# Writing and reading only the needed pair blocks, a three-tile last lookup with a 61st gather, and rearranged waits in a recommendation tower

### What does this kernel compute?

```python
e = jnp.stack([tbl_0[ids[:, 0]], ..., tbl_26[ids[:, 26]]], axis=1)     # (512, 27, 128)
interactions = jnp.einsum('bnd,bmd->bnm', e, e)
i, j = jnp.triu_indices(27, k=1)
z = interactions[:, i, j]                                              # (512, 351)
h = jnp.concatenate([z, dense_ctx], axis=1)                            # 351 + 16
h = jnp.maximum(h @ W_top1 + b_top1, 0.0)                              # 512 wide
h = jnp.maximum(h @ W_top2 + b_top2, 0.0)                              # 256 wide
y = h @ W_top3
```

### Which lines change?

Of each tile's products only the blocks of pairs that are read are written, in more and smaller DMAs with two semaphores, so a chunk is read once its own block is there. The twelfth pick makes three tiles (384 columns), and the fourth tile of that feature comes from a 61st gather. The scratch write of GpSimd comes after each quad among the first 21 gathers, and then ahead of gathers 21, 25, ..., 41, where it also waits for a one-hot matrix. Quad 9 moves ahead of tile 0's products, and quads 10 and 11 between the two units of tile 1. The ids of the first pick come in two halves on two queues. The first layer waits for PSUM banks one by one, and the warm-up of TensorE has 14 matmuls, not 10.

```diff
+    def quad(t, q):
+        return QUADS[q] + [FG] if t == T - 1 and q == NQ - 1 else QUADS[q]
+    def looked_up(k):
+        return B - P if k == FP - 1 else B
...
-    WARM_UP = 10
+    WARM_UP = 14
...
-    DENSE_FROM = 10
+    SHORT = CH.count(min(CH))
+    HELD = range(21, 21 + 4 * (FP - SHORT), 4)
...
-        def write_blocks(eng, t, s):
-            src = gram[s:P:S, t % 2, s, :, :].rearrange("q (b j) g -> q b (j g)", b=NB)
-            eng.dma_start(blocks[t, :, s, :, :].rearrange("b q x -> q b x"), src).then_inc(blocks_out[t], 16)
+        def write_last_block(eng, t, s):
+            last_i = (H - 1) * GI + J
+            eng.dma_start(blocks[t, NB - 1, s, 0:last_i, :],
+                          gram[s:S * last_i:S, t % 2, s, WIDTH * (NB - 1):F, :].rearrange("q j g -> q (j g)")
+                          ).then_inc(last_block_out[t], 16)
+        def write_other_blocks(eng, t, s, first, end):
+            src = gram[S * first + s:S * end:S, t % 2, s, 0:WIDTH * (NB - 1), :]
+            eng.dma_start(blocks[t, 0:NB - 1, s, first:end, :].rearrange("b q x -> q b x"),
+                          src.rearrange("q (b j) g -> q b (j g)", b=NB - 1)).then_inc(other_blocks_out[t], 16)
...
-        steps = units(0) + [("write", 0)] + quads(9, 10) + units(1) + [("write", 1)] + quads(10, 12) + [("read", 0)]
+        steps = quads(9, 10) + units(0) + [("write", 0), ("unit", U)] + quads(10, 12) + [("unit", U + 1), ("read", 0), ("write", 1)]
...
-                for x, f in enumerate(QUADS[q]):
+                for x, f in enumerate(quad(t, q)):
+                    if number in HELD:
+                        pool.wait_ge(hot_ready, 2 * (SHORT + HELD.index(number) + 1))
+                        pauses = write_scratch(pauses)
                     pool.indirect_dma_start(
...
-                    if n < DENSE_FROM and x == len(QUADS[q]) - 1:
-                        if pauses:
-                            pool.wait_ge(paused, pauses)
-                        pool.memset(pause[:, :], 0.0).then_inc(paused, 1)
-                        pauses += 1
+                    number += 1
+                    if x == len(quad(t, q)) - 1 and number < HELD[0]:
+                        pauses = write_scratch(pauses)
...
-                        last = pe.matmul(psP[:, k % 2, :], parts[:, k % 2, x, c, :], hot[:, k % 2, c, :],
+                        last = pe.matmul(psP[:, k % 2, 0:looked_up(k)], parts[:, k % 2, x, c, :], hot[:, k % 2, c, 0:looked_up(k)],
...
-                if c == 0:
-                    products = U * (T if t == T - 1 else T - 1)
-                    pe.wait_ge(gram_dve, products)
-                    pe.wait_ge(gram_act, products)
+                products = U * (T if t == T - 1 else T - 1)
...
-                for n in ORDER:
+                for n in ORDER if c == NC - 1 else range(N1):
+                    if c == 0:
+                        pe.wait_ge(gram_act if n % 2 else gram_dve, products - 1 + n // 2)
...
+            def first_hot():
+                shape = [V, HOT_SPLIT, B // 2]
+                numbers = psN[:, 0, 0:HOT_SPLIT].unsqueeze(2).to_broadcast(shape)
+                dve.wait_ge(first_ids_in, 16)
+                dve.tensor_tensor(hot[:, 0, 0:HOT_SPLIT, 0:B // 2], pick_ids[:, 0, 0:B // 2].unsqueeze(1).to_broadcast(shape),
+                                  numbers, ALU.is_equal).then_inc(half_hot_ready, 1)
...
-            act.dma_start(pick_ids[:, 0, :], picked_ids[0].partition_broadcast(V)).then_inc(pick_ids_in[0], 16)
+            act.dma_start(pick_ids[:, 0, 0:B // 2], picked_ids[0, 0:B // 2].partition_broadcast(V)).then_inc(first_ids_in, 16)
```

More of the change, by code:

```diff
@@ L24, in dlrm_tower @@
     P = 128
-    FG = len(gathered_tables)
+    FG = len(gathered_tables) - 1
     FP, B = picked_ids.shape
@@ L44, in dlrm_tower @@
     NB = F // WIDTH
+    GI = G // H
+    OTHER_I = WIDTH * (NB - 1) - 1
+    OTHER_WRITES = H + 1
     NC = len(CHUNKS)
@@ L64, in dlrm_tower @@
     L1_SIGNALS = [0, N1, N1 + 2, N1 + 4]
-    SP_READS = [(0, 1), (0, 1, 2, 3), (0, 1, 2, 3), (0, 2)]
-    ACT_READS = [(2, 3), (), (), (1,)]
+    SP_READS = [(0, 1, 2), (0, 1, 2, 3), (0, 1, 2, 3), (0, 2)]
+    ACT_READS = [(3,), (), (), (1,)]
     ctx = ExitStack()
@@ L77, in sem @@
             return ctx.enter_context(nc.semaphore(name))
-        ids_sb = sb("ids_sb", [P, T, FG], i32)
+        ids_sb = sb("ids_sb", [P, T, FG + 1], i32)
         pick_ids = sb("pick_ids", [V, TABLES, B], i32)
@@ L136, in dlrm_tower @@
         gathered = [[sem(f"gathered_{t}_{q}") for q in range(NQ)] for t in range(T)]
+        first_ids_in = sem("first_ids_in")
         pick_ids_in = [sem(f"pick_ids_in_{k}") for k in range(FP)]
@@ L142, in dlrm_tower @@
         last_hot_ready = sem("last_hot_ready")
+        half_hot_ready = sem("half_hot_ready")
         hot_ready = sem("hot_ready")
@@ L154, in dlrm_tower @@
         gram_act = sem("gram_act")
-        blocks_out = [sem(f"blocks_out_{t}") for t in range(T)]
+        last_block_out = [sem(f"last_block_out_{t}") for t in range(T)]
+        other_blocks_out = [sem(f"other_blocks_out_{t}") for t in range(T)]
         chunk_in = [[sem(f"chunk_in_{t}_{c}") for c in range(NC)] for t in range(T)]
@@ L165, in dlrm_tower, with wait_block_of, wait_written @@
         out_done = sem("out_done")
-        def write_blocks(eng, t, s):
-            src = gram[s:P:S, t % 2, s, :, :].rearrange("q (b j) g -> q b (j g)", b=NB)
-            eng.dma_start(blocks[t, :, s, :, :].rearrange("b q x -> q b x"), src).then_inc(blocks_out[t], 16)
+        def write_last_block(eng, t, s):
[7 more added lines that the diff above has]
+                          src.rearrange("q (b j) g -> q b (j g)", b=NB - 1)).then_inc(other_blocks_out[t], 16)
+        def wait_block_of(eng, t, c):
+            if CHUNKS[c][0][0] == NB - 1:
+                eng.wait_ge(last_block_out[t], 16 * S)
+            else:
+                eng.wait_ge(other_blocks_out[t], 16 * OTHER_WRITES)
+        def wait_written(eng, t):
+            eng.wait_ge(last_block_out[t], 16 * S)
+            eng.wait_ge(other_blocks_out[t], 16 * OTHER_WRITES)
         def read_pairs(eng, t, c):
@@ L196, in quad_views @@
         def quad_views(n):
-            fs = QUADS[n % NQ]
+            fs = quad(*divmod(n, NQ))
             return (ET[:, n // NQ, :, fs[0]:fs[-1] + 1, :],
@@ L236, in _ @@
                     sp.wait_ge(last_hot_ready, k - TABLES + 1)
-                if k >= 1:
+                if k == 0:
+                    sp.dma_start(pick_ids[:, 0, B // 2:B], picked_ids[0, B // 2:B].partition_broadcast(V)).then_inc(pick_ids_in[0], 16)
+                else:
                     sp.dma_start(pick_ids[:, k % TABLES, :], picked_ids[k].partition_broadcast(V)
@@ L255, in _ @@
                 sp.wait_ge(gram_act, U * (t + 1))
-                write_blocks(sp, t, 0)
-                sp.wait_ge(blocks_out[t], 16 * S)
+                write_last_block(sp, t, 0)
+                for h in range(H):
+                    write_other_blocks(sp, t, 0, GI * h, GI * h + OTHER_I)
                 for c in SP_READS[t]:
+                    wait_block_of(sp, t, c)
                     read_pairs(sp, t, c)
@@ L275, in _, with write_scratch @@
             pool.wait_ge(ids_in, 16)
+            def write_scratch(pauses):
+                if pauses:
+                    pool.wait_ge(paused, pauses)
+                pool.memset(pause[:, :], 0.0).then_inc(paused, 1)
+                return pauses + 1
             pauses = 0
+            number = 0
             for n in range(T * NQ):
@@ L285, in _ @@
                     ).then_inc(gathered[t][q], 16)
-                    if n < DENSE_FROM and x == len(QUADS[q]) - 1:
-                        if pauses:
-                            pool.wait_ge(paused, pauses)
-                        pool.memset(pause[:, :], 0.0).then_inc(paused, 1)
-                        pauses += 1
-            pool.wait_ge(blocks_out[T - 1], 16 * S)
+                    number += 1
+                    if x == len(quad(t, q)) - 1 and number < HELD[0]:
+                        pauses = write_scratch(pauses)
+            wait_block_of(pool, T - 1, 3)
             read_pairs(pool, T - 1, 3)
@@ L298, in transposes @@
                 t, q = divmod(n, NQ)
-                pe.wait_ge(gathered[t][q], 16 * len(QUADS[q]))
+                pe.wait_ge(gathered[t][q], 16 * len(quad(t, q)))
                 if n >= 2:
                     wait_copied(pe, n - 1)
-                for x, f in enumerate(QUADS[q]):
+                for x, f in enumerate(quad(t, q)):
                     last = pe.transpose(psT[:, n % 2, x, :], rows[:, n % RING, x, :], ident[:, :])
@@ L316, in pick @@
                             pe.wait_ge(high_ready, 1)
+                        if k == 0 and x == 0 and c == 0:
+                            pe.wait_ge(half_hot_ready, 1)
                         if x == 0:
@@ L434, in quad_copy @@
                     dve.tensor_copy(*quad_views(n)).then_inc(et_dve, 1)
```

(38 more changed lines are left out.)

### What does the profiler show before the change?

How to read it: one execution, slowest core, us unless ns; L and a number is a source line. 1 busy time by engine, 2 the same in 40 slices (tenths; PEclk the granted TensorE clock), 3 DMA queues, 4 the chain that set the end, 5 groups by cost and what they waited for, 6 DMA issues and landing times.

```text
span 142.3 us, 2467 instructions
## 1 busy us (share of the span) xinstructions
PE 109.9 (77%) x1016; PEld 90.8 (64%) x1016; DVE 74.5 (52%) x67; ACT 71.5 (50%) x100; POOL 70.6 (50%) x79
## 2 busy tenths in 40 slices
PE   5799899999899989998052110039968999999894
PEld 5668687776778767776040000039957998899792
DVE  2599999999999999990000000014437122451221
ACT  4199999999999999980020000002635121151021
POOL 2487878878888887877777777400000000000100
PEclk9999999999999999999965555555999999999999
DMA  2986688888558699211111111100335543003400
GB/s 64 343 315 225 241 192 253 276 260 259 190 214 253 160 398 294 59 55 37 55 55 55 54 52 42 55 0 5 121 86 117 115 100 50 0 5 124 71 0 1
DMA packets 15573, 18.67 MB, mean 131 GB/s; under 512 B 9265, under 2 KB 11389, under 8 KB 15434
## 3 DMA queue, kind: packets, MB, share of 16 engines
q1 hardware_dynamic: 11239, 13.21, 30.1%
q0 software_dynamic: 1968, 3.99, 9.4%
q10 hardware_dynamic: 2355, 1.32, 3.4%
HBM read 16.74 MB, written 1.77 MB: 130 GB/s over the span
## 4 chain that ended last, share of the span: by engine, by line
PE 36%; DVE 35%; issue 24%; DMA 3%; ACT 0%; DVEq 0%
DVE hot L444 23%; PE psG L340 13%; DVE parts L449 10%; PE psG L368 5%; PE psH L352 5%; PE psH L384 4%; DMA pick_ids<-in_picked_ids 3%; PE psG L323 3%; PE psT L303 2%; PE psG L384 1%; PE psH L399 1%; DVE ET L434 0%; PE psG L399 0%; ACT h L556 0%; DVE h L472 0%
## 5 line engine op out<-in xcount | busy, mean ns | idle before, releaser
L282 POOL DMA_INDIRECT rows<-in_tbl,ids_sb x60 | 65.1, 1085 | 20.2 <-issue 16.5
L323 PE MATMUL psG<-hot,parts 128*128 128x512 f32 x216 | 56.1, 409 | 2.9 <-DVE hot L444 1.2
L323 PEld LDWEIGHTS psG<-hot,parts 128*128 128x128 f32 x216 | 39.6, 193 | 16.0 <-DVE hot L444 4.9
L444 DVE TENSOR_TENSOR hot<-pick_ids,psH 128x1536 fp32r<-128x1536 int32 (+1 forms) x24 | 44.2, 1881 | 3.3 <-DMA pick_ids<-in_picked_ids 3.3
L340 PE MATMUL psG<-ET 128*52 128x54 f32 x512 | 19.1, 232 | 24.9 <-issue 24.8
L340 PEld LDWEIGHTS psG<-ET 128*52 128x52 f32 x512 | 17.2, 146 | 27.1 <-issue 25.1
L457 DVE COPY gram<-psG 128x432 f32<-128x432 f32 x8 | 7.3, 909 | 40.5 <-remote 32.0
L537 ACT COPY gram<-psG 128x432 f32<-128x432 f32 x8 | 7.2, 904 | 29.6 <-PE psG L340 29.6
L178 POOL DMA_DIRECT2D zT<-pair_blocks x1 | 0.9, 886 | 40.6 <-DMA pair_blocks<-gram 40.6
L526 ACT ACTIVATE hot<-pick_ids,row_no 128x512 fp32r<-128x512 int32 x30 | 19.7, 721 | 0.0
L449 DVE TENSOR_TENSOR parts<-table,parts 128x1024 fp32r<-128x1024 f32 (+1 forms) x12 | 16.2, 1352 | 0.0
(11 more groups left out here) (33 smaller groups left out, 41.9 us busy)
## 6 DMA issues: line engine op xcount, KB each, us to landing
table<-in_tbl SPq DMA_DIRECT2D x6, 640.0 KB
table<-in_tbl SPq DMA_DIRECT2D x6, 512.0 KB, 5.2
pick_ids<-in_picked_ids SPq DMA_DIRECT2D x11, 256.0 KB, 3.1
w_sb<-in_w SPq DMA_DIRECT2D x1, 1024.0 KB
rows<-in_tbl,ids_sb POOLq DMA_INDIRECT x60
pair_blocks<-gram SPq DMA_DIRECT2D x4, 216.0 KB, 2.6
pair_blocks<-gram ACTq DMA_DIRECT2D x4, 216.0 KB, 2.7
w_sb<-in_w SPq DMA_DIRECT2D x1, 512.0 KB
```

Of the source, the lines that this page charges most:

```text
L282: pool.indirect_dma_start(out=rows[:, n % RING, x, :], out_offset=None, in_=gathered_tables[f], in_offset=bass.IndirectOffsetOnAxis(ap=ids ...
L323: last = pe.matmul(psP[:, k % 2, :], parts[:, k % 2, x, c, :], hot[:, k % 2, c, :], start=x == 0 and c == 0, stop=x == 1 and c == CH[k] - 1)
L444: dve.tensor_tensor(hot[:, k % 2, first:end, :], pick_ids[:, k % TABLES, :].unsqueeze(1).to_broadcast(shape), numbers.unsqueeze(2).to_broa ...
```

### What were the times without the change?

| what | value |
|---|---|
| time, median of 3 runs | 143.79 us (143.72 to 144.15) |
| time of the profiled execution | 144.11 us |
| its span in the trace | 142.3 us |
| PE / DVE / ACT / POOL busy | 109.9 / 74.5 / 71.5 / 70.6 us |
| mean granted clock of TensorE | 0.904 |

### What did the forecast say?

The hole made by GpSimd's unbroken gathers was taken to set the end, with 47 us following in order: 143.8 + 1.25 - 2 - 0.6 - 1.6 - 0.4 is 140.4 us, between 135 and 143.5.

### Did it help?

Slower: a run takes 14.4% more time than it did.

The changed kernel took 164.74 us (median, 163.25 to 165.64) where the kernel before took 143.76 us (143.33 to 144.69) beside it: a ratio of 1.144, 95% interval 1.139 to 1.148. The forecast was 140.4 us, between 135 and 143.5. The profiled execution spans 161.8 us against 142.3, so 19.5 us have to be found in the traces.

What follows compares the result with a forecast made beforehand.

Steps and rivals of the forecast that it cites:

- Smaller writes and the waits by bank: DRAM writes of pair values and first-layer PSUM waits: off the path, but for about 0.4 us at the last tile.
- The strongest way to the other side: Hole opens as now, ends 2.5 us later (61st gather, more DMAs); reordering frees only 1.5: 144.8 us; slower overall 0.13.
- The waits for one-hot matrices: GpSimd's waits ahead of gathers: should hold nothing, as GpSimd is behind the one-hot matrices already.
- the 384 columns and the halved ids: Picks: last one 5.18 us to about 3.9, ids perhaps 0.7 us more; earns nothing behind the hole by itself.
- a hole of some 28 us: Between last pick and products: unbroken gathers slow the other engines; it ends about 4.6 us after the last gather is done.
- The unbroken train of gathers: GpSimd after its last scratch write: moving that from gather 38 to 41 opens the hole later, 2 us gained.
- The 61st gather: GpSimd's train of gathers: one more gather lengthens it by 1.25 us.
- 2 for tile 0's products: Behind the hole: part of tile 0's two units, 4.04 us there today, is done before it, 2 us saved.
- 0.6 for quad 9: Behind the hole: quad 9 leaves that stretch, 0.6 us saved.
- 1.6 for quads 10 and 11: Ahead of tile 2: quads 10 and 11 between two units hide a wait of 1.63 us, 1.6 us saved.

### Why was the prediction wrong?

**The main cause of the loss** is the row counts of the new writes of pair values to DRAM. The kernel before wrote 64 rows with each DMA and kept nearly all 16 DMA engines busy (a share of 9 tenths); the changed kernel wrote 58, 17 and 49 rows with each and kept one to about six of them busy. With nothing changed but the row counts, to 64 and 32, the changed kernel fell from 164.7 to 143.5 us. With the new writes as the only change, the kernel before rose from 144.2 to 160.0 us. Both directions give the same cause, at 16 to 21 us.

**"Smaller writes and the waits by bank are off the path but for about 0.4 us at the last tile."** This is the step that failed. It counted bytes and instructions: fewer bytes per tile, a little more to issue. A DMA's time depended on how its rows divide among the engines. The last tile's 282 packets took 8.1 us, where the 384 of before took 1.4. With such writes the round trip through DRAM is on the path: the chain that ended last had none of them before, and then 8.4, 8.7 and 4.9 us of writes and 5.2 us of a late read. There was little slack to take it: in the kernel before, TensorE was busy for 42.3 of the 47 us behind the hole, the stretch in which it crawls while GpSimd gathers. And 4.0 us of the loss are two first layers that ran in part at half clock behind these waits, 5.69 and 5.62 us in place of 3.57 and 3.77. The rule of the Trainium skill ("DMA: Bandwidth & Descriptors", on why a DMA increments its semaphore by 16 and not by 1) gives 2, 1 and 7 engines for 58, 17 and 49 rows, and the DMA shares agree; the row counts could be worked out from the changed kernel's text.

**The strongest way to the other side, 144.8 us, was by a later end of the hole and more and smaller DMAs to issue.** It named the right object and the wrong cost. The number of DMAs costs next to nothing: with all of them kept and only their rows changed, the kernel took 143.5 us.

**"The waits for one-hot matrices should hold nothing, since GpSimd is behind them already."** Wrong. These waits stand ahead of gathers 21, 25, ..., 41. In the changed kernel GpSimd stood still for 6.24 us at a held gather, and around it VectorE and ScalarE stood still too (6.8 and 7.6 us). Without the hold, this early idle stretch was gone, and the changed kernel took 160.7 in place of 164.7 us (by the ratios, 1.105 in place of 1.144, 5 us less). The picks then ended at 64.5 us, the 2 us gained that the forecast had for the 384 columns and the halved ids. They had ended at 72.7 us with the hold, yet the hole ended only 2.6 us earlier without it (96.1 for 98.7), as the last gather began only 3.0 us earlier: most of the gain in the picks goes into the hole. With writes of 64 and 32 rows, dropping the hold gave 143.2 us against 143.5, which cannot be told from nothing (ratios 0.988 to 0.996 and 0.978 to 0.999). Why it was worth 4 to 5 us beside writes of 58, 17 and 49 rows and so little beside writes of 64 and 32 is not settled.

**Between the picks (the twelve table look-ups on TensorE) and the products lies a hole of some 28 us in which TensorE crawls, and its end follows the last gather.** Right. With the 15 gathers of the last tile left out the kernel before took 123.9 us in place of 144.1, and the hole ended 3.2 us after the start of the last gather. In the other traces it was 4.1 to 5.6 us, so the distance is no constant.

**The unbroken train of gathers, without scratch writes, opens the hole, so a last scratch write three gathers later lets part of tile 0's products through: 2 us.** The reason is wrong. With scratch writes of GpSimd between all groups of gathers, the kernel before took 143.5 against 144.2 us, within noise, and the hole ended at about 95 us as before. More of tile 0's products did get through: when the crawl ended, 53 of its 128 matmuls were left in the changed kernel with writes of 64 and 32 rows, against 84 before. But 58 were left, too, with the scratch writes back in their old places (and writes of 58, 17 and 49 rows), so the later scratch write was not needed for it. What let them through is open, and it was worth little: 10.3 us of product matmuls stood on the chain between the hole and the tower, against 10.6.

**"The 61st gather lengthens the train by 1.25 us."** Right for the gather itself: without the hold, the last gather began at 91.10 us, 1.30 later than at 89.80. The hold, which was priced at nothing, added 2.1 to 3.0 us to that: with it the last gather began at 93.24 us with writes of 64 and 32 rows and at 94.08 with the changed kernel's own. With 64 and 32 rows the hole then ended at 97.72 us instead of 95.37.

**The new order and the smaller last write free 4.6 us behind the hole: 2 for tile 0's products, 0.6 for quad 9, 1.6 for quads 10 and 11, 0.4 at the last tile.** Mis-sized. With writes of 64 and 32 rows, the stretch behind the hole was 44.2 us where it had been 46.9, so 2.7 us. Most of it, 2.2 us, is waits of TensorE between the hole and the tower that are gone, in place of 1.6; from the tower's first matmul on both kernels need 32.3 us, so the 0.4 us at the last tile are not seen. The hole ends 2.35 us later, and the two nearly cancel: 141.9 us of trace against 142.3. All the rest of the change together was worth 0.8 us, and the interval of its ratio (0.989, 0.978 to 0.999) hardly clears nothing.

### What carries over to other kernels?

Before the bytes of a new DMA are priced, look at the count of its outermost dimension: 64 and 32 rows kept 7 tenths of the engines and more busy here, 58, 17 and 49 rows one to six of 16, and leaving out unneeded rows made writes on the critical path take 4.8 to 8.9 us, where the median write had taken 2.7. The sign in a profile, here, was a DMA busy share at or under three tenths while an engine waited for that DMA.

Where a stretch of the program lasts as long as another engine's train, work saved ahead of it is lost in it; shorten the train first. Here 15 gathers fewer were worth 20 us, while picks that ended 2 us earlier brought no earlier end of the hole: 96.1 us, with one gather more, against 95.4.

### What did the runs show of the hardware that was not expected?

While only gathers ran and VectorE rested, TensorE slowed to single steps: in the kernel before, its matmul records of the first product unit begin at 74.31, 75.02, 77.13, 77.85 and 79.95 us, multiples of about 0.70 us apart, where 128 of them take 3.32 us when nothing holds them. These rows of the kernel before show it:

```profile
84.88 0.25 PE L340 MATMUL psG<-ET 128*52 128x54 f32 x1 [1.15 <-issue]
87.67 0.25 PE L340 MATMUL psG<-ET 128*52 128x54 f32 x1 [2.55 <-issue]
90.47 0.25 PE L340 MATMUL psG<-ET 128*52 128x54 f32 x1 [2.55 <-issue]
```

The granted clock is 0.50 from 75.0 to 95.3 us, the lower of the two levels (1.2 of 2.4 GHz), but that alone does not put 2.55 us between two matmuls: behind the crawl, still at 0.50, 84 of them take 4.04 us. The full level is granted again from 99.4 us on, 4 us after the crawl. The early idle stretch of the changed kernel looks related: the matmul records of the ninth pick end by 50.8 us and those of the tenth by 55.4, four gathers run from 52.4 to 57.1, and VectorE and ScalarE, which wait for the ninth pick, go on together at 59.3. That the hole lasts with the gathers was shown by leaving 15 of them out. What in them holds TensorE back is open: a lack of scratch writes between them is not it, and nothing else was tried. During the picks the same gathers ran with no such effect, with VectorE busy; that VectorE's rest is needed for the hole was seen, not tested.

The other direction is seen too: a gather of GpSimd that begins just behind the start of VectorE's split of a 128x1280 table takes 2.22 to 2.23 us in place of 0.94. There are four such pairs in the kernel before, the split of 41.15 us and the gather of 41.24 among them; one of the four in the changed kernel without held gathers reads:

```profile
51.15 1.48 DVE L506 TENSOR_TENSOR parts<-table,parts 128x1280 fp32r<-128x1280 f32 x1
51.23 2.23 POOL L329 DMA_INDIRECT rows<-in_tbl,ids_sb  x1 [0.16 <-issue]
```

By the Trainium skill ("SBUF — State Buffer", SBUF: two separate sides), a VectorE instruction with two SBUF inputs holds a port pair that it shares with GpSimd against a GpSimd instruction that reads SBUF. The trace agrees: the split has two SBUF inputs (table and parts), the gather reads its row numbers from SBUF (ids_sb), and these gathers end 0.8 us after the split does. Beside the building of one-hot matrices, whose second input lies in PSUM (psH), gathers take 0.94 to 0.97 us. That the shared port is the cause was not tested.
